# Last stage of a recommender kernel: rows as (token, 32 rows) on the lanes, one weighing stationary per group, new order of the pair

### What does this kernel compute?

```python
phase = jnp.arctan2(Ii * Rj - Ri * Ij, Ri * Rj + Ii * Ij)
f = jnp.cos(phase) * strength[..., None]                 # (rows, i, j, 512)
sup_r = jnp.einsum('bijd,bjd->bd', f, R)
sup_i = jnp.einsum('bijd,bjd->bd', f, I)
norm = jnp.sqrt(jnp.sum(sup_r ** 2 + sup_i ** 2, axis=-1, keepdims=True) + 1e-08)
sup_r = sup_r / norm
sup_i = sup_i / norm
mr = sup_r @ meas_Mr.T - sup_i @ meas_Mi.T
mi = sup_r @ meas_Mi.T + sup_i @ meas_Mr.T
amp = jnp.sqrt(mr ** 2 + mi ** 2)
z = jax.nn.gelu(_ln(amp @ post_W.T + post_b, post_g, post_be), approximate=False)
h = jnp.concatenate([z, r_x], axis=1)
h = jnp.maximum(h @ W_top1 + b_top1, 0.0)
h = jnp.maximum(h @ W_top2 + b_top2, 0.0)
y = h @ W_top3
```

### Which lines change?

A lane of the last stage now holds one token of four consecutive rows: lane 32 n + b has token n of rows 4 b to 4 b + 3 of the tile. The tokens of a row so lie on different lanes, and a matmul can add over them. For each of the four rows of a lane (g), one stationary `share` of 128 x 128 holds the strengths of those 32 rows; it weighs the unit vectors (real and imaginary part) and the zero marks over the tokens i, and the result is multiplied with the unit vector of token j on VectorE (`weigh`). No pair cosines are formed. The sum over the tokens is taken by TensorE together with the transposition, with the 0/1 matrix `pick` as the moving operand (`turn_sup`), and the norm by eight products with a column of ones (`sum_squares`). The scratch of the tokens is laid out by token, the strengths go through a DRAM scratch into the new order in the first stage, and 1/norm is refined with one VectorE pass less and one ScalarE square more. The order of a step is new: the quarters of the measurement stand between the weighings, the second tile's weighing stands in front of the post product, and the first top product of a pair ends its step, while the second and third layer go into the next step.

```diff
+            pool.wait_ge(gathered, 16 * RT * N)
+            pool.dma_start(t["s_rows"].rearrange("r p a -> p r a"), rows[:, :, :]).then_inc(strength_moved, 16)
+            pool.wait_ge(strength_moved, 16)
+            for i in range(N):
+                for g in range(4):
+                    pool.dma_start(t["strength"][32 * i:32 * i + 32, :, N * g:N * g + N],
+                                   t["s_rows"].rearrange("r (b g) a -> g b r a", g=4)[g, :, :, N * i:N * i + N])\
+                        .then_inc(strength_moved, 16)
...
+            def load(r):
+                if r >= 2:
+                    sp.wait_ge(sup_turned, 2 * (r - 1))
+                sp.dma_start(ri[:, r % 2, :, :, :].rearrange("p g c f -> p (g c f)"),
+                             t["RI"][r].rearrange("n (b g) c f -> (n b) (g c f)", g=G)).then_inc(ri_loaded[r % 2], 16)
...
+            def shares(r):
+                pe.wait_ge(share_ready, r + 1)
+                for k in range(6):
+                    half, c = k // 3, k % 3
+                    item = share_item(r, k)
...
+                    item_free(item)
+                    for n in range(2):
+                        g = 2 * half + n
+                        x = u[:, r % 2, g, c, :] if c < 2 else zero[:, g, :]
+                        mm = pe.matmul(bank[:, 2 * (item % 2) + n, :],
+                                       share[:, r % 2, N * g:N * g + N, :].rearrange("p j b -> p (j b)"), x,
+                                       start=True, stop=True)
+                    mm.then_inc(item_done, 1)
+
+            def turn_sup(r):
...
+                for half in range(2):
+                    pe.wait_ge(weighed, 2 * r + half + 1)
+                    for c in range(2):
+                        for g in (2 * half, 2 * half + 1):
+                            for d in range(DT):
+                                mm = pe.matmul(bank[:, 4 + c, d * P + g:(d + 1) * P:G],
+                                               ri[:, r % 2, g, c, d * P:(d + 1) * P], pick[:, :], start=True, stop=True)
+                        if half:
+                            mm.then_inc(sup_turned, 1)
+
+            def sum_squares(r):
...
+                for k in range(2 * DT):
+                    mm = pe.matmul(bank[:, 2 * (item % 2), 0:1], sup_sq[:, k // DT, (k % DT) * P:(k % DT + 1) * P],
+                                   ones[:, :], start=k == 0, stop=k == 2 * DT - 1)
+                mm.then_inc(item_done, 1)
...
+            for p in range(PAIRS):
+                r, q = 2 * p, p - 1
+                if p >= 1:
+                    measure(q, 0)
+                    measure(q, 1)
+                if p >= 2:
+                    top2(q - 1)
+                shares(r)
+                if p >= 1:
+                    sum_squares(r - 1)
+                if p >= 2:
+                    top3(q - 1)
+                if p >= 1:
+                    measure(q, 2)
+                turn_sup(r)
+                if p >= 1:
+                    measure(q, 3)
+                shares(r + 1)
+                if p >= 1:
+                    post(q)
+                sum_squares(r)
+                if p >= 1:
+                    turn_z(q)
+                turn_sup(r + 1)
+                if p >= 1:
+                    top1(q)
...
             def newton(r):
 
+                dve.wait_ge(inv_guess, 3 * (r + 1))
+                dve.scalar_tensor_tensor(out=norm2(r), in0=norm2(r), scalar=-0.5, in1=inv2[:, :, :],
+                                         op0=ALU.mult, op1=ALU.mult).then_inc(unit_ready, 1)
                 dve.wait_ge(unit_ready, 4 * r + 1)
+                dve.scalar_tensor_tensor(out=inv(r), in0=norm2(r), scalar=1.5, in1=inv(r),
+                                         op0=ALU.add, op1=ALU.mult).then_inc(unit_ready, 1)
...
+            def weigh(r, half):
+                g = slice(2 * half, 2 * half + 2)
+                item = share_item(r, 3 * half)
+                u_r, u_i = u[:, r % 2, g, 0, :], u[:, r % 2, g, 1, :]
+                for k, x in ((0, u_r), (1, u_i)):
+                    dve.wait_ge(item_done, item + k + 1)
+                    dve.tensor_tensor(x, bank[:, slot(item + k), :], x, ALU.mult).then_inc(item_used, 1)
+                dve.wait_ge(item_used, item + 2)
+                dve.tensor_tensor(u_r, u_r, u_i, ALU.add).then_inc(parts_added, 1)
+                dve.wait_ge(parts_added, 2 * r + half + 1)
+                dve.wait_ge(item_done, item + 3)
+                dve.tensor_tensor(u_r, bank[:, slot(item + 2), :], u_r, ALU.add).then_inc(item_used, 1)
+                dve.wait_ge(item_used, item + 3)
+                dve.tensor_tensor(ri[:, r % 2, g, :, :], ri[:, r % 2, g, :, :],
+                                  u[:, r % 2, g, 0:1, :].broadcast_to((P, 2, 2, 512)), ALU.mult).then_inc(weighed, 1)
...
+            for p in range(PAIRS):
                 r, q = 2 * p, p - 1
+                if p >= 1:
+                    split_sup(r - 1)
+                if p >= 2:
+                    low(h_hi, h_lo, q - 1)
                 newton(r)
                 unit(r, 0)
+                unit(r, 1)
+                add_squares(r + 1)
+                if p == 0:
+                    for j in (2, 3, 4):
+                        split.lo(dve, j)
+                if p >= 1:
+                    amp(q, 0)
+                weigh(r, 0)
+                if p >= 1:
+                    amp_low(q, 0)
+                weigh(r, 1)
+                mark_zero(r + 1)
+                if p >= 1:
+                    norm_eps(r - 1)
+                if r + 2 < RT:
+                    build_share(r + 2)
+                newton(r + 1)
+                unit(r + 1, 0)
+                if p >= 1:
                     norm_inv(q)
+                    amp(q, 1)
+                unit(r + 1, 1)
+                if p >= 1:
+                    amp_low(q, 1)
+                split_sup(r)
+                if p == 0:
+                    for j in (5, 6, 7, 8):
+                        split.lo(dve, j)
+                weigh(r + 1, 0)
+                if r + 2 < RT:
+                    add_squares(r + 2)
+                weigh(r + 1, 1)
+                if p >= 1:
                     post(q)
                     z_rows(q)
+                if r + 2 < RT:
+                    mark_zero(r + 2)
+                norm_eps(r)
+                if r + 3 < RT:
+                    build_share(r + 3)
+                if p >= 1:
                     low(z_hi, z_lo, q)
...
-        t["RI"] = chip.scratch("RI_scratch", (RT, P, N, 2, 512))
+        t["RI"] = chip.scratch("RI_scratch", (RT, N, P, 2, 512))
```

More of the change, by code:

```diff
@@ L83, in encoder_first_layer @@
         ids = sb("ids_sb", [P, RT, N], I32)
+        rows = sb("strength_rows", [P, RT, N * N])
         x_loaded = [chip.sem(f"a_x_loaded{i}") for i in range(2)]
@@ L148, in _ @@
                     pool.indirect_dma_start(
-                        out=t["strength"][:, r, i * N:(i + 1) * N], out_offset=None,
+                        out=rows[:, r, i * N:(i + 1) * N], out_offset=None,
                         in_=t["tables"][i],
@@ L1119, in store @@
                     pool.wait_ge(r_done, 4 * u + r + 5)
-                    pool.dma_start(t["RI"][4 * half + r, :, n], ri[:, r, :, :]).then_inc(ri_stored[r], 16)
+                    pool.dma_start(t["RI"][4 * half + r, n], ri[:, r, :, :]).then_inc(ri_stored[r], 16)
             with pool.Fori(0, N - 1) as n:
@@ L1314, in interference_and_top @@
 def interference_and_top(nc, chip, t, out):
-    PAIRS = ((0, 1), (0, 2), (0, 3), (1, 2), (1, 3), (2, 3))
-    OFF = [(i, j) for i in range(N) for j in range(N) if i != j]
+    G = 4
+    LANES = P // G
     W = 2 * P
+    PAIRS = RT // 2
     with ExitStack() as mem:
@@ L1344, in interference_and_top @@
         pieces.append((t["wt2"], [x[:, :, :] for x in w2]))
[L1345 to L1352, removed]
+        ri = sb("ri_in", [P, 2, G, 2, 512])
+        u = sb("u", [P, 2, G, 2, 512])
+        inv2 = sb("inv2", [P, G, 512])
+        zero = sb("zero", [P, G, 512])
+        pick = sb("pick", [P, LANES])
+        share = sb("share", [P, 2, G * N, LANES])
+        ones = sb("ones", [P, 1])
+        tiny = sb("tiny", [P, 1])
+        sup_sq = sb("sup_sq", [P, 2, 512])
         inorm = sb("inorm", [P, 2])
-        strength = sb("strength_now", [P, 2, N * N])
-        diag = sb("diag", [P, 2, len(OFF), P])
         sup_t = [parts(f"sup_t{c}", [P, DT, W]) for c in ("r", "i", "n")]
@@ L1422, in flat, with norm2, inv, share_item @@
             return x.rearrange("p a b -> p (a b)")
+        def norm2(r):
+            return u[:, r % 2, :, 0, :]
+        def inv(r):
+            return u[:, r % 2, :, 1, :]
+        def share_item(r, k):
+            return 6 * r + max(r - 1, 0) + k
+        def sum_item(r):
+            return 6 * min(r + 2, RT) + r
+        def slot(item):
+            return slice(2 * (item % 2), 2 * (item % 2) + 2)
         block = mem.enter_context(nc.Block())
@@ L1444, in _ @@
```

(291 more changed lines are left out.)

207 lines of the change are left out of this document (62 added, 145 removed).

### Where does the old version spend its time?

The page is one execution under the profiler, slowest core; times in us unless marked ns, Lnnn a source line. Parts: engine busy times, 40 slices in busy tenths (PEclk is TensorE's granted clock), DMA queues, the critical chain, the costliest instruction groups (busy, mean ns, idle before and its releaser), DMA issues. The chain is left out here.

```text
span 3244.4 us, 42334 instructions
## 1 busy us (share of the span) xinstructions
PE 3052.1 (94%) x16400; PEld 2562.9 (79%) x16400; DVE 1471.5 (45%) x2390; ACT 994.0 (31%) x1606; POOL 210.0 (6%) x275
## 2 busy tenths in 40 slices
PE   9999999998999999999799999998799999588886
PEld 7888888886888888888799999998688888256565
DVE  3222222222521144122566677666434342788871
ACT  3111111112621145112333433333313231444432
POOL 4000000000101121111000000000000000000000
PEclk9999999999999999999899999999799999789997
DMA  5222222232634355235422222222443422311100
GB/s 173 79 78 78 77 75 77 78 103 66 194 101 101 100 162 156 74 88 144 156 104 103 92 83 84 103 103 97 141 145 128 156 90 91 122 51 58 58 6 7
DMA packets 138970, 323.12 MB, mean 100 GB/s; under 512 B 22784, under 2 KB 55568, under 8 KB 132752
## 3 DMA queue, kind: packets, MB, share of 16 engines
q1 hardware_dynamic: 114032, 240.23, 22.1%
q0 software_dynamic: 24864, 81.89, 8.6%
HBM read 219.31 MB, written 102.76 MB: 99 GB/s over the span
## 5 line engine op out<-in xcount | busy, mean ns | idle before, releaser
L41 PE MATMUL psum<-w_hi,x_hi 128*128 128x512 f32 x1152 | 449.3, 390 | 7.7 <-DVE w_lo L205 7.7
L43 PE MATMUL psum<-w_hi,x_lo 128*128 128x512 f32 x1152 | 449.1, 390 | 0.0
L42 PE MATMUL psum<-w_lo,x_hi 128*128 128x512 f32 x1152 | 449.1, 390 | 0.0
L41 PE MATMUL psum<-h_hi,w_hi 128*128 128x512 f32 x1024 | 399.8, 390 | 3.6 <-DVE s_lo L502 3.2
L43 PE MATMUL psum<-h_hi,w_lo 128*128 128x512 f32 x1024 | 398.6, 389 | 0.0
L42 PE MATMUL psum<-h_lo,w_hi 128*128 128x512 f32 x1024 | 398.4, 389 | 0.0
L205 DVE TENSOR_TENSOR w_lo<-w_raw,w_hi 128x512 fp32r<-128x512 f32 x144 | 99.0, 692 | 560.2 <-ACT w_hi L171 560.0
L475 DVE TENSOR_TENSOR w_lo<-w_raw,w_hi 128x512 fp32r<-128x512 f32 x176 | 121.5, 691 | 440.7 <-ACT w_hi L417 439.9
L171 ACT ACTIVATE w_hi<-w_raw 128x512 fp32r<-128x512 f32 x144 | 90.8, 631 | 603.8 <-PE psum L43 603.7
L41 PEld LDWEIGHTS psum<-w_hi,x_hi 128*128 128x128 f32 x1152 | 217.0, 188 | 52.8 <-DVE x_lo L220 7.7
L417 ACT ACTIVATE w_hi<-w_raw 128x512 fp32r<-128x512 f32 x176 | 110.8, 630 | 465.0 <-PE psum L43 456.1
(11 more groups left out here) (239 smaller groups left out, 6058.5 us busy)
## 6 DMA issues: line engine op xcount, KB each, us to landing
w_raw<-in_w SPq DMA_DIRECT2D x320, 256.0 KB, 2.7
y_scratch<-y_rows POOLq DMA_DIRECT2D x64, 256.0 KB, 2.3
z<-y_scratch POOLq DMA_DIRECT2D x16, 1024.0 KB, 6.3
oT_scratch<-o_hi SPq DMA_DIRECT2D x16, 1024.0 KB, 4.0
oT_scratch<-o_lo SPq DMA_DIRECT2D x16, 1024.0 KB, 5.9
oT_hi<-oT_scratch SPq DMA_DIRECT2D x16, 1024.0 KB, 10.3
oT_lo<-oT_scratch SPq DMA_DIRECT2D x16, 1024.0 KB, 11.7
ri_in<-RI_scratch SPq DMA_DIRECT2D x8, 2048.0 KB, 8.1
```

The source lines that it names most:

```text
L41: pe.matmul(out, a_hi, b_hi, start=start, stop=False)
L42: pe.matmul(out, a_hi, b_lo, start=False, stop=False)
L43: return pe.matmul(out, a_lo, b_hi, start=False, stop=stop)
```

### How long did it take before?

| | |
|---|---|
| time, median of 3 runs | 3245.49 us (3242.41 to 3246.16) |
| the profiled execution | 3246.0 us, span 3244.4 us |
| TensorE busy, whole span | 3052.1 us (94%) |
| VectorE busy, whole span | 1471.5 us (45%) |
| ScalarE busy, whole span | 994.0 us (31%) |
| granted TensorE clock, mean | 0.970 |
| last stage | from about 2770 us to the end |

### What did the forecast say?

Each last-stage pair was taken as bound by one serial chain, about 92.5 us against 98.9. Three pairs save about 19 us, the opening 11, the drain adds 3: -27, with 2 back for the clock, giving 3220 us (3200 to 3244).

### Faster or slower?

The kernel now needs 1.4% more time.

| | before | after |
|---|---|---|
| time, median | 3245.81 us | 3290.89 us |
| ratio to before, 95% interval | | 1.0139 (1.0125 to 1.0154) |
| span of the profiled execution | 3244.4 us | 3289.4 us |
| TensorE busy, whole span | 3052.1 us | 3090.0 us |
| VectorE busy, whole span | 1471.5 us | 1409.5 us |

The account below looks back on a forecast made before the run.

Parts of the forecast that it names:

- the price of the turn: Last stage, superposition: 32 small f32 products replace 8 transposes, estimated at 4 to 7 us with 32 columns.
- 2 us for the clock: Whole kernel: 2 us taken back for TensorE restarting at the lower clock after its new idle stretches.
- The shape of the pair: Pair of token tiles, last stage: one long serial chain from measure quarters to first top product, about 92.5 us.
- VectorE's saving: Last stage: VectorE work falls 8.8 us per tile, 17.6 us per pair, of which little reaches the end.
- The way to the other side: Serial post, GELU, top product: small products at twice the price, half clock after waits; pair 101 us, about 3250; slower 0.11.
- The opening's 11 us: Start of the last stage: a shorter chain for the first two tiles, still waiting for weight pieces, saves about 11 us.
- The drain: End of the kernel: stays, and gets about 3 us more because the previous pair's top product now stands in it.
- 12 long weighing products saved: TensorE, last stage: a tile keeps 12 of 24 f32 weighing products of 512 columns, so 10.6 us go.

### Why was the prediction wrong?

The forecast was 3220 us (3200 to 3244), 25 us faster; measured were 3290.89 us, 45 us slower.

**Main cause: the new turn of the superposition brought TensorE's own clock down and kept it down.** The change takes the sum over the tokens with 32 f32 products of 32 columns a tile where 8 transposes stood. While the first turn of a pair runs without a gap, the granted clock falls from 1.00 to 0.50, the lower of its two levels; the second begins at 0.50 and stays there for its 13.5 us. With the same products widened to 128 columns (the identity as the moving operand, which drops the sum) the clock stays at 1.00 in the first turn and comes back to 1.00 within the second, the turns of all 8 tiles cost TensorE 63.3 us in place of 93.9, and the kernel took 3251.0 us. So 40 of the 45 us went away with more columns, not fewer. Narrow products with contiguous writes took 3292.6 us: the pattern of the writes has no part in it.

**The step that failed was the price of the turn, first by its count and then by the clock.** The prediction took 4 to 7 us a turn, from two products of 128 columns in 0.46 us, assuming that fewer columns cost less or the same. Without that discount its own row gives 7.4 us for 32 products. Each product is two records with a load of a stationary each, and at the upper level a record takes 112 ns whether 32 or 128 columns move, 7.2 us for 64. At the lower level it takes 213 ns: the two turns of a pair took 8.40 and 13.49 us on the chain, 22 us in place of 11. The Trainium skill, "TensorE: Matmul & The Clock Gate", section "LDWEIGHTS (loading the stationary operand)", gives a load by the columns of the stationary alone, by an estimate from its formula 107 ns for 128; this trace is near that at the upper level and at twice that at the lower. Sixteen products of 64 columns, half the stationaries and the same columns, took 41.9 us in 8 tiles, and the kernel 3239.9 us. With 8 transposes a tile (8 records, without the token sum) it took 3229.5 us, 21 us less than with the wide products.

**The prediction allowed 2 us for the clock, and only for restarts after idle stretches.** The larger fall came in work: the trace counts TensorE as fully busy when the clock drops. The mean clock of a pair went from 0.97 to 0.83. The quarter of the measurement behind the first turn began at the lower level; from the turn's end to the instruction that waits for it there are 7.6 us, and 5.7 with the wide turn. For the first top product behind the second turn it is 10.0 against 7.5 us, but this product began at the lower level in the kernel before too, where it took 9.2 us.

The restarts that it did foresee cost more than 2 us as well. After a stretch with hardly any product the second tile's weighing runs at the lower level:

```profile
3046.00:3050.00 4.00, 0.00 (x0) 0.00 (x0) 4.00 (x5) 3.97 (x3) 0.00 (x0) 0.75 0.00 0
3050.00:3054.00 4.00, 2.49 (x3) 1.17 (x4) 3.72 (x4) 1.75 (x2) 0.00 (x0) 0.50 0.00 0
```

Two of its pieces in this pair took 3.60 and 3.40 us on the chain, where the same piece of the first tile took 1.98: about 3 us in one pair. With the turn as 8 transposes the first of them took 3.77 us, so this is not the narrow turn's doing.

**The shape of the pair was right, the fit partly luck.** The prediction summed a pair to 92.5 us by one long chain: quarters of the measurement, weighing, quarters, weighing, post product, GELU, first top product. With the turn as 8 transposes (it leaves out the token sum) a pair took 92.2 us and the kernel 3229.5 us. But the two turns of a pair took about 3 us there and stand in the sum with about 11, so by an estimate from these numbers its other terms were too small by some 8 us a pair, the restarts among them. In the kernel after the change a pair takes 111.6 us. VectorE's saving of 16 us a pair was there as forecast (17.6) and did not shorten the pair, as the prediction said for most of it: VectorE's two longest waits in a pair are now 15.7 us (behind the turn and a measurement quarter) and 8.5 us (behind the first top product):

```profile
DVE raw_t L1874 <- ACT rows_x L1700: 15.7, 1, 15.7
DVE act_t_lo L1908 <- ACT act_t_hi L1730: 8.5, 1, 8.5
```

The way to the other side that the prediction named (small products at twice its price, half the clock after each wait, a pair of 101 us, 3250 us in all) had the right ingredients in the wrong place: it put them on post, GELU and top product and behind waits, not on the turn and in work.

**The opening's 11 us were not there.** From VectorE's first instruction of the last stage to the first measurement it takes 112.2 us, as before (112.6). The turn of the second tile stands right in front of that measurement and took 12.4 us; with 8 transposes the same stretch took 104.6 us, with the 32 wide products 107.6. So the turn ate most of what the opening saves.

**The drain was right:** 76.3 us from the last top product's end in a pair, 3.8 us more than the 72.5 us from the same point, the start of the last measurement, before; 3 us were forecast.

**The new place of the post product helped.** With the post product put back in front of the second tile's weighing the kernel took 3300.8 us, 10 us more, and VectorE then waits up to 8.6 us for the weighing. So the new order of these two is not the cause of the loss.

**What stays open:** no run keeps the result and the upper clock at once, so what the change would be worth with a better turn is not known: the runs that leave the token sum out took 3229.5 us with 8 transposes and 3251.0 us with 32 wide products, and the latter is no faster than the kernel before. How the chip decides on the clock was not looked into.

### What carries over to other kernels?

Price a run of small f32 products by its stationaries, not by its columns, and look at the clock that the trace grants while it runs: here the clock halved under products with 32 moving columns although the engine had no gap, and widening them to 128 columns, which drops the sum, took 40 us off. Before TensorE is given a sum that another engine did, count the stationaries: 12 long weighing products saved (10.6 us a tile at the price before) were paid back in full by 32 short ones (11.7 us a tile). A busy share says nothing of it; put the granted clock beside it for every stretch that the change adds.

### What did the runs show of the hardware that was not expected?

The granted clock fell from 1.00 to 0.61 and then 0.50 in stretches in which TensorE was busy 4.00 of 4.00 us, with products of 32 columns, and rose from 0.57 to 1.00 while products of 128 columns ran. At the upper level a record of an f32 product with a fresh stationary took 112 ns with 32 columns (35 loads started within 3.8 us) and 112 ns with 128 (64 records in 7.14 us): the fourfold columns cost nothing. At the lower level it took 213 ns with 32 columns. Writing every fourth column of PSUM instead of neighbouring ones cost nothing (93.9 against 94.0 us for 512 records).
